# Row shifts inside SBUF, issued as runs of 112 and 15 partitions

**Profile.** The page is one execution under the profiler, slowest core; times in us unless marked ns, Lnnn a source line. Parts: engine busy times, 40 slices in busy tenths (PEclk is TensorE's granted clock), DMA queues, the critical chain, the costliest instruction groups (busy, mean ns, idle before and its releaser), DMA issues. The chain is left out here.

```text
span 294.7 us, 5906 instructions; the slowest of 8 cores (288.8 to 294.7 us)
## 1 busy us (share of the span) xinstructions
PE 221.5 (75%) x2058; PEld 179.1 (61%) x2058; DVE 191.7 (65%) x408; ACT 158.5 (54%) x339; POOL 156.4 (53%) x157
## 2 busy tenths in 40 slices
PE   7738557374878898898699769988996998877434
PEld 2527447253656776777577668767774776766324
DVE  3895993998457777875677475666765866634122
ACT  2095002323656966976768655765667696673101
POOL 3228513949686677846584584469265838003030
PEclk9775995599589999999999978995999999997859
DMA  6994000000211002000300200030002003010000
GB/s 123 282 245 136 0 2 9 0 0 3 68 42 42 2 2 59 11 2 12 81 2 5 56 15 2 5 80 9 2 11 64 3 7 94 2 28 2 16 11 18
DMA packets 12852, 11.46 MB, mean 39 GB/s; under 512 B 5998, under 2 KB 10008, under 8 KB 12824
## 3 DMA queue, kind: packets, MB, share of 16 engines
q1 hardware_dynamic: 12824, 11.09, 15.0%
HBM read 5.78 MB, written 0.52 MB: 21 GB/s over the span
## 5 line engine op out<-in xcount | busy, mean ns | idle before, releaser
L1095 POOL TENSOR_TENSOR rn<-ss,minus_half 128x16 f32<-128x16 f32 x16 | 46.6, 2910 | 16.3 <-DVE ss L913 15.7
L687 ACT ACTIVATE pS<-p_s,nbias,rn 128x128 f32<-128x128 f32 x128 | 46.4, 473 | 0.1
L324 PE MATMUL p_qk<-wqkv,hT 128*128 128x512 f32 x96 | 29.0, 442 | 11.6 <-DVE hT L881 11.6
L1076 POOL TENSOR_TENSOR qk<-t 128x512 f32<-128x512 f32 x16 | 20.4, 1275 | 27.6 <-DVE t L892 27.6
L324 PEld LDWEIGHTS p_qk<-wqkv,hT 128*128 128x128 f32 x96 | 18.3, 205 | 18.9 <-DVE hT L881 15.6
L498 PE MATMUL p_qk<-Vs,pT 128*64 128x65 f32 x256 | 20.0, 237 | 10.4 <-ACT sq L653 10.4
L917 DVE TENSOR_REDUCE nmax<-p_s 128x8 f32<-128x1024 f32 x16 | 19.6, 1224 | 12.6 <-PE p_s L478 12.6
L498 PEld LDWEIGHTS p_qk<-Vs,pT 128*64 128x64 f32 x256 | 18.0, 150 | 13.7 <-issue 13.6
L1102 POOL TENSOR_TENSOR mrs<-mrs,minus_half 128x2 f32<-128x2 f32 x8 | 5.6, 701 | 38.7 <-DVE mrs L966 38.5
L911 DVE TENSOR_REDUCE ss<-sq 128x16 f32<-128x1024 f32 x16 | 19.5, 1217 | 9.6 <-ACT sq L653 9.6
L888 DVE TENSOR_TENSOR t<-p_qk,tab 128x512 f32<-128x512 f32 x32 | 21.9, 685 | 5.5 <-PE p_qk L324 5.4
(11 more groups left out here) (116 smaller groups left out, 544.8 us busy)
## 6 DMA issues: line engine op xcount, KB each, us to landing
Vs<-V SPq DMA_DIRECT2D x28, 130.0 KB, 2.3
t<-in_wqkv_dram SPq DMA_DIRECT2D x1, 768.0 KB, 9.8
hidden<-in_wqkv_dram SPq DMA_DIRECT2D x1, 768.0 KB, 5.8
outs<-in_w_dram SPq DMA_DIRECT2D x2, 341.0 KB, 8.7
x<-in_x_dram SPq DMA_DIRECT2D x4, 128.0 KB, 4.9
wave<-in_wave_dram SPq DMA_DIRECT2D x1, 512.0 KB, 6.1
back<-in_back_dram SPq DMA_DIRECT2D x1, 512.0 KB, 6.0
tab<-in_rope_dram SPq DMA_DIRECT2D x1, 512.0 KB, 11.2
```

Of the source, the lines that this page charges most:

```text
L324: last = nc.tensor.matmul(out, weights(a), moving(b), start=(k == 0), stop=(k == 2))
L687: last = nc.scalar.activation(pS[:, m % 2, j, :], p_s[:, j * P:(j + 1) * P], ACT.Exp, bias=nbias[:, m % 2, j:j + 1], scale=rn[:, m % 2, h: ...
L1076: nc.gpsimd.tensor_tensor(qk[:, m % 2, 0:INNER], t1[:, m % 2, 0:INNER], t2[:, m % 2, 0:INNER], ALU.add).then_inc(q_added, 1)
L1095: nc.gpsimd.tensor_tensor(rn[:, m % 2, :], ss[:, m % 2, :], minus_half[:, :], ALU.pow).then_inc(rn_done, 1)
```

**Starting point.**

- time, median of 3: 298.26 us (296.74 to 303.38)
- profiled execution, span of the slowest core: 294.7 us
- spans of the 8 cores: 288.8 to 294.7 us
- granted TensorE clock, median of each die: 0.889 and 0.893
- busy: TensorE, VectorE, ScalarE, GpSimd: 75%, 65%, 54%, 53%
- DMA: 12852 packets, 11.46 MB

**Reference program.**

```python
def shift_token(t):
    t1, t2 = jnp.split(t, 2, axis=-1)
    t2 = jnp.pad(t2, ((0, 0), (1, 0), (0, 0)))[:, :-1]
    return jnp.concatenate([t1, t2], axis=-1)

def _layer(x, ...):                       # x: 16 x 512 x 128 over the chip
    qkv = shift_token(x) @ wqkv
    ...
    x = x + o @ wo                        # local attention, window 64
    h = layernorm(shift_token(x)) * lg + lb
    a, g = jnp.split(h @ w1 + b1, 2, axis=-1)
    return x + (a * gelu(g)) @ w2 + b2
```

**Patch.** Each run of 127 partitions is issued as two DMAs, partitions 1 to 112 and 113 to 127 of the target. The waits count the larger number of completions. The transfer of one row stays as it is, and so do the shifts of V.

```diff
+RUNS = ((1, 113), (113, P))
+
+
+def shift_parts(b):
+    return len(RUNS) + (1 if b else 0)
...
-                sp.dma_start(x3[1:P, r, 2, :], x3[0:P - 1, r, 0, :]).then_inc(xs_in[b], 16)
+                for lo, hi in RUNS:
+                    sp.dma_start(x3[lo:hi, r, 2, :], x3[lo - 1:hi - 1, r, 0, :]).then_inc(xs_in[b], 16)
                 if b:
                     sp.dma_start(x3[0:1, r, 2, :], x3[P - 1:P, r - 1, 0, :]).then_inc(xs_in[b], 16)
...
-                sp.dma_start(xa3[1:P, r:r + CB, 2, :], xa3[0:P - 1, r:r + CB, 0, :]).then_inc(ms_in[j % 2], 16)
+                for lo, hi in RUNS:
+                    sp.dma_start(xa3[lo:hi, r:r + CB, 2, :], xa3[lo - 1:hi - 1, r:r + CB, 0, :]).then_inc(ms_in[j % 2], 16)
                 sp.dma_start(xa3[0:1, first:r + CB, 2, :], xa3[P - 1:P, first - 1:r + CB - 1, 0, :]).then_inc(ms_in[j % 2], 16)
...
-            need(eng, ms_in[j % 2], 16 * 2 * (j // 2 + 1))
+            need(eng, ms_in[j % 2], 16 * (len(RUNS) + 1) * (j // 2 + 1))
...
-                need(pe, xs_in[b], 16 * (2 if b else 1) * (m // BLKS + 1))
+                need(pe, xs_in[b], 16 * shift_parts(b) * (m // BLKS + 1))
...
-                        need(pool, xs_in[following % BLKS], 16 * 2 * (following // BLKS + 1))
+                        need(pool, xs_in[following % BLKS], 16 * shift_parts(following % BLKS) * (following // BLKS + 1))
```

**Estimate beforehand.** The prediction took VectorE's waits for the MLP shift, slow on one DMA engine, as what counts: 2.0 us at the end plus some 7 in five other waits, together 9, from 298.3 to about 289.5 us, range 284.5 to 295.5.

**Effect.** The edit saved 5.8% of the run time.

| | before | after |
|---|---|---|
| time, median | 299.91 us (296.74 to 303.38, n 4) | 280.30 us (279.89 to 291.34, n 4) |
| ratio of undisturbed runs | | 0.9417, 95% interval 0.9356 to 0.9479 |
| profiled span, slowest core | 294.7 us (core 7) | 278.6 us (core 1) |
| granted TensorE clock, median of each die | 0.889, 0.893 | 0.909, 0.904 |
| VectorE waits for the MLP's shift | 15.4 us in 6 waits | 2.3 us in 3 waits |

The ratio compares undisturbed runs alone: left out are 291.34 us after, where one die had a granted clock near 0.83, and 301.56 and 303.38 us before, which lie over 1.5% above the fastest, so that 280.15 us stands against 297.50.

The account below looks back on a forecast made before the run.

Parts of the forecast that it names:

- That one place waits, and one engine is the reason: Only VectorE's first MLP operation waits for shifts, 15.4 us in 6 of 8 cases; 127 rows go to a single engine.
- 2.0 us off each shift: At each MLP shift, issue to landing takes 3.9 us against 5.8 once 112 and 15 rows divide over 16 and 15 engines.
- the third issue: The one-row transfer behind the two cut copies on the queue: starts after 2.1 us, lands about 1.8 us later.
- the 3.9 us that had been forecast: Time for an MLP shift after the cut: 2.1 us until the third issue starts plus about 1.8 until it lands.
- The clock, put at nothing: The forecast's 9 us gain comes from shift waits alone, with no term for TensorE's clock.
- Of the five other waits some 7 us come off on the path: VectorE's five MLP-shift waits before the last, mean 2.4 us: some 7 us gained, as attention's copy and rotations stand behind.
- The other side, a queue held up by making descriptors: On the issuing queue, making some 254 descriptors takes the time; a third issue adds some 0.7 us per shift, ending near 303.
- can't finish issuing before that engine has drained: At the last MLP shift, the one-row transfer's 2.78 us issue waits for the single engine carrying the 127-row run.

**Why it came out further than predicted.**

**The main cause.** A run of 127 rows goes through about one of the 16 DMA engines (DMA share 0.08), at 18 GB/s; VectorE stood 15.4 us in wait for six such copies ahead of the MLP, and behind two of these waits TensorE was granted little more than half its clock for some microseconds. Cutting the copies into 112 and 15 rows took 13.1 us of wait and 4.4 us of slow clock away. The kernel went to 0.9417 of its time; with the MLP's copies alone cut it was 0.9437, with those of x alone 0.9994.

**That one place waits, and one engine is the reason: right.** The prediction took the MLP's shift as the only one that counts, and a number of rows without a divisor as what puts it on one engine. A cut into 113 and 14 rows, with as many DMAs, kept the engine share of 0.08, the 18 GB/s and 12.4 us of wait, and took 294.76 us against 296.1. A cut into 122 and 5, two engines, doubled the rate to 39 GB/s and took 279.75 us.

**"2.0 us off each shift": too small, and of little weight.** At the last MLP the time from issue to reader fell from 5.8 to 3.3 us, by 2.5. The forecast had the third issue start after 2.1 us; it was 1.6. But the kernel with two engines had just the 3.9 us that had been forecast, and wasn't slower for it.

**The clock, put at nothing: the step that failed most.** The sum, 2.0 us at the end and 7 in the five other waits, had no term for TensorE's clock. In the slot (one period of the pipeline) with the longest wait TensorE was busy 1.06 us of 4, and the following 8 us were granted 0.57 and 0.58 of full speed; after the change it was 1.00 there. With the copies left as they were and idle matmuls in the gaps, the clock stayed at 1.00 and the kernel took 292.22 us against 296.02; apart from their waits, the two slots concerned took 12.2 us each instead of 14.5 and 14.4, 4.4 us together. This agrees in kind with the Trainium skill, "TensorE: Matmul & The Clock Gate", section "HAM oscillation — how this bites in real kernels", where waits for DMA of some 3 to 5 us between stretches of matmuls bring the clock down each time. Here shorter gaps did it: none of TensorE's in that slot was over 2.1 us. Nor did every wait bring it down: on the same core the slots with waits of 2.2 and 2.1 us took 12.2 us beside them, at a granted clock of 1.00, and why these were spared stays open.

**"Of the five other waits some 7 us come off on the path": the other step that failed.** These five add up to 12.0 us before and 1.3 after, so 10.7 went away, and 9.9 of it reached the end. Two slots show it one to one: 14.44 us became 12.28 where a wait of 2.21 went away, 14.33 became 13.05 where 1.27 did. In the two others the slot came to 12.9 us and not to 12.2, so that 0.8 us of the wait was taken up by other work. The prediction had itself named why the waits count, that the attention's copy and the rotations stand behind them in VectorE's queue. At its own 2.0 us off each, the five would have given almost 10; it counted 7 and gave no reason for the difference.

**The sum as measured.** 2.5 us at the last MLP, 9.9 in the five other waits, 4.4 of clock and 0.9 more at the end whose cause wasn't tested, less the 1.5 by which the profiled core began later, make up the 16.1 us by which the span fell, to 0.1. 9 had been forecast.

**The other side, a queue held up by making descriptors: not so.** The one-row transfer behind the long run took 2.78 us to issue before and 0.69 after, with more packets in all (13572 against 12852). What held the queue up goes with the number of engines: with 113 rows on one engine two issues took 3.10 us, with 112 rows on sixteen 1.58, with 122 rows on two 1.80. But the queue wasn't held until the engine had drained, as the prediction had it ("can't finish issuing before that engine has drained"). Before the change that issue ended at 278.70 us, and after it the long run was still moving, at the share and rate of one engine (the last three columns are the granted clock, the DMA share and GB/s):

```profile
279.00:279.50 0.50, 0.00 (x0) 0.00 (x0) 0.00 (x0) 0.00 (x0) 0.00 (x0) 0.50 0.08 18
```

**What to carry to other kernels.**

For every DMA on the critical path, look at the DMA share while it runs: 0.08 with 16 engines is about one engine, and a run whose number of rows has no divisor up to 16 (127, 113) deserves a cut where one part has a good divisor; two engines may already be enough, since what counts is only whether the copy lands before its reader is reached. When a wait holds an engine whose queue continues with work on the path, count it nearly in full: here 12.3 of 13.1 us came off. And look at the granted clock in the stretches right behind it: a gap that TensorE shares can cost a second time, here 2.3 us behind a wait of 3.6 and 2.1 behind one of 2.3.

**What was not expected of the hardware.**

- The issue of a one-row DMA took 2.78 us behind a run of 127 rows of two blocks on one engine, and 0.69 us behind the 112 and 15. A DMA that goes to one engine holds up the queue that issues it, not only its own reader.
- The clock fell behind several short gaps. In the slot with the longest wait TensorE stood idle 2.1, 1.0 and 0.8 us with short transposes between, and the clock fell; on two cores of the same run, where the first gap was 0.7 to 0.9 us, the stretch behind was granted 0.57 and 0.59 all the same. Four idle matmuls of some 0.5 us each, two in the first gap and two in the second, kept it up and paid for themselves.
- In the kernel after, the granted clock was 1.00 in every stretch of 4 us between 116 and 252 us, on all 8 cores at work.
